# Attention with a gated mix on one core: values of two groups behind the scores of every odd step, out-projections of both in the even steps

## The chip, the cores and the metric

The kernel runs on one core of a Trainium2 chip. The time is that of one execution on the device, in microseconds (us). A core has TensorE (matmuls, PE in the profile; its weight loads are PEld), ScalarE (ACT), VectorE (DVE), GpSimd (POOL) and SyncE (SP, which issues the DMAs here). The engines run side by side, each through its own program in order, and wait for each other by semaphores. Matmuls write to PSUM, which has eight banks of 128 x 512 fp32. ScalarE and VectorE read them from there.

## The reference

The input x has 16 batches of 256 tokens and 128 channels. It is normalised, then goes through causal attention with 16 heads of 64 channels and, beside it, through a gated mix; both are added to x.

```python
xn = layernorm(x)                                # eps 1e-5
qkv = einsum('bse,ehd->bshd', xn, qkv_w) + qkv_b # 16 heads, q, k, v of 64 each
logits = einsum('bqhd,bkhd->bhqk', q, k) / 8     # masked to k <= q
attn = einsum('bhqk,bkhd->bqhd', softmax(logits), v)
a = einsum('bqhd,hde->bqe', attn, out_w) + out_b
xr, xk = (mu * xn + (1 - mu) * xn_prev for mu in (mu_r, mu_k))  # xn_prev: one token earlier
f = sigmoid(xr @ W_r.T) * (square(relu(xk @ W_k.T)) @ W_v.T)
return x + a + f
```

## The kernel before

The work of a batch is four steps, and each step handles one group of four heads (two pairs). The order of all work is written out by hand: each engine's block has a `step_work(s)`, called for steps -4 to 63 by `run`; the last step and what follows it is a function `drain`. A `Step` knows its place t in the batch (0 to 3), and `s.back(n)` is the step n earlier. There is no scheduler: what an engine's `step_work` lists is its order.

Each group goes through a pipeline over several steps:

- Scores (`score_pair`, L482): for each pair of heads four matmuls into `ps_head[k]`, which use 64 rows of the array. VectorE adds the mask and finds the maxima (`top_head`, L734), ScalarE makes the exponentials (`exp_head`, L659), VectorE inverts the sums and VectorE and GpSimd norm (`norm_head`).
- One step later `turn_head` (L496) transposes probs into the same `ps_head[k]`, in three pieces a head; VectorE copies heads 0, 2 and 3 and ScalarE head 1 to `probsT` (`copy_head`).
- Two steps after the scores `pv_work` (L551) multiplies values and `probsT` into the bank `ps_attn`, with 64 columns of the array to a head.
- Three steps after, ScalarE (`attn_hi`, L676) and VectorE (`split_attn`, L773) split the result into a high and a low part, and `out_work` (L509) adds its six matmuls to `ps_out`. Projections with split operands take three matmuls for one product (`split_product`, L421).

Beside these, each step has up to four side jobs (`JOBS`, L39): "qk p" projects the queries and keys of a pair (six matmuls), "v n" values (three matmuls of 512 columns), "xT" transposes the next batch's xn, and "mix_rk" and "mix_v" are the gated mix. They share two banks, `ps_side[0]` and `ps_side[1]`, by turns: job i goes to bank i % 2. TensorE's `side_work` (L428) waits until the engine that reads the job before in its bank is done. For a qk job this is ScalarE, with two activations (L640) and the semaphore `qk_ready`.

TensorE's step is in this order (L562): scores, jobs 0 and 1, the out-projection, job 2, transposes of probs, job 3, values. ScalarE's (L682): split of attn, exp 0, job 0, exp 1, job 1, exp 2, job 2, probsT copy of head 1, exp 3, job 3.

## Time and profile before

| | us |
|---|---|
| median of 3 runs | 506.4 (506.3 to 506.53) |
| the profiled execution | 506.1 |
| its span, first to last instruction | 504.3 |
| TensorE busy | 498.5 (99%) |
| VectorE busy | 433.0 (86%) |
| ScalarE busy | 432.2 (86%) |
| GpSimd busy | 227.5 (45%) |
| TensorE's granted clock, mean | 1.00 (2.4 GHz) |

Busy time is the time in which an engine has an instruction under way. TensorE's matmuls overlap, and their ends are modelled, so a start of one and the start of the next say more than a duration. In a timeline each row has the start in us from the span's start, the time covered, the engine, the source line, the operation, what it writes and reads, and how many instructions it stands for; behind it, in brackets, the idle time before it and what ended it. The DMAs move 8.78 MB in all, 17 GB/s, and are of no concern here.

### The profile page before, as it was taken

What the parts mean: (1) busy time and instruction counts of PE and PEld (TensorE: products, weight loads), DVE (VectorE), ACT (ScalarE), POOL (GpSimd) and SP (SyncE); (2) the same over time, 40 slices, a digit from 0 to 9 for tenths busy, and PEclk for the clock granted to TensorE, in tenths of its full rate; (3) what the DMA queues carried; (4) which work ended last, traced back from release to release, by engine and by line L of the source; (5) the groups of instructions that cost most, each with busy time, mean ns of one, the idle gap of its engine ahead of it and who ended that gap; (6) DMA issues with size and microseconds to landing.
All of it is one profiled execution on the core that took longest, in us unless ns stands there. A gap on an engine that the chain in (4) does not pass through costs nothing.

```text
span 504.3 us, 16411 instructions
## 1 busy us (share of the span) xinstructions
PE 498.5 (99%) x4377; PEld 429.4 (85%) x4377; DVE 433.0 (86%) x2266; ACT 432.2 (86%) x1542; POOL 227.5 (45%) x420
## 2 busy tenths in 40 slices
PE   8999999999999999999999999999999999999997
PEld 7878888888888888888888888888888888888886
DVE  5998898898888888898888988988888988988876
ACT  5898898898898988988988988988989889889884
POOL 5774435354453444425444353544524444254441
DMA  6000000101001010010100001010010100100000
GB/s 213 14 2 2 23 10 0 31 0 31 0 0 31 0 31 0 0 31 0 31 0 21 10 0 31 0 31 0 0 31 0 31 0 0 31 0 21 3 22 12
DMA packets 11599, 8.78 MB, mean 17 GB/s; under 512 B 1472, under 2 KB 11072, under 8 KB 11584
## 3 DMA queue, kind: packets, MB, share of 16 engines
q1 hardware_dynamic: 11008, 8.59, 5.6%
q8 instruction: 7, 0.11, 0.1%
q10 hardware_dynamic: 576, 0.01, 0.1%
q14 instruction: 8, 0.07, 0.0%
HBM read 6.50 MB, written 2.10 MB: 17 GB/s over the span
## 4 chain that ended last, share of the span: by engine, by line
PE 96%; DVE 2%; issue 1%; ACT 1%; DMA 0%; POOL 0%; DVEq 0%; ACTq 0%; POOLq 0%
PE ps_side L424 32%; PE ps_head L492 19%; PE ps_attn L547 18%; PE ps_head L506 17%; PE ps_out L424 9%; PE ps_side L441 1%; DMA x_in<-x 0%; PE ps_side L547 0%; ACT qk L640 0%; DVE scores L741 0%; DVE probsT L767 0%; DVE xn L827 0%; DVE probs L758 0%; PE ps_out L537 0%; ACT probs L664 0%
## 5 line engine op out<-in xcount | busy, mean ns | idle before, releaser
L664 ACT ACTIVATE probs<-scores,neg_top 128x128 f32<-128x128 f32 (+1 forms) x512 | 229.5, 453 | 60.5 <-DVE neg_top L741 60.5
L352 POOL TENSOR_TENSOR probs<-probs,inv_total 128x128 f32<-128x128 f32 (+1 forms) x256 | 124.3, 506 | 232.0 <-DVE inv_total L751 232.0
L741 DVE CUSTOM_DVE_ANT_0 scores<-ps_head,mask 128x128 f32<-128x128 f32 (+1 forms) x512 | 156.9, 353 | 33.0 <-issue 32.9
L640 ACT ACTIVATE qk<-ps_side,bias 128x256 f32<-128x256 f32 x256 | 104.6, 460 | 0.7 <-PE ps_side L424 0.7
L767 DVE COPY probsT<-ps_head 128x384 f32<-128x384 f32 x191 | 97.0, 547 | 7.4 <-PE ps_head L506 4.0
L492 PE MATMUL ps_head<-qk 64*128 64x256 f32 (+1 forms) x1024 | 101.1, 337 | 0.6 <-ACT probsT L674 0.3
L664 ACT ACTIVATION_READ_ACCUMULATOR probs<-scores,neg_top 128x1 f32 x512 | 100.0, 195 | 0.0
L492 PEld LDWEIGHTS ps_head<-qk 64*128 64x128 f32 x1024 | 83.3, 187 | 17.6 <-issue 10.8
L547 PE MATMUL ps_attn<-probsT,v 128*64 128x256 f32 x992 | 94.3, 332 | 0.1
L506 PE MATMUL ps_head<-ident,probs 128*128 128x128 f32 x768 | 94.3, 273 | 0.0
L506 PEld LDWEIGHTS ps_head<-ident,probs 128*128 128x128 f32 x768 | 86.6, 141 | 4.5 <-issue 0.2
L547 PEld LDWEIGHTS ps_attn<-probsT,v 128*64 128x64 f32 x992 | 61.4, 136 | 30.9 <-DVE probsT L767 5.7
L758 DVE TENSOR_SCALAR probs<-probs,inv_total 128x128 f32<-128x128 f32 (+1 forms) x256 | 77.0, 343 | 2.9
L424 PE MATMUL ps_side<-xnT_hi,wq_hi 128*128 128x256 f32 x128 | 42.6, 333 | 0.6 <-ACT qk L640 0.5
L741 DVE DVE_READ_ACCUMULATOR2_ANT neg_top<- 128x1 f32 x512 | 42.6, 83 | 0.0
L770 DVE TENSOR_TENSOR attnT_lo<-ps_attn,attnT_hi 128x512 fp32r<-128x512 f32 x62 | 42.5, 686 | 0.0
L751 DVE RECIPROCAL inv_total<-total 128x2 f32<-128x2 f32 x256 | 40.0, 156 | 0.2 <-ACT probs L664 0.2
L680 ACT CAST attnT_hi<-ps_attn 128x512 fp32r<-128x512 f32 x62 | 36.9, 595 | 1.3 <-PE ps_attn L547 1.1
L424 PE MATMUL ps_out<-attnT_hi,wo_hi 128*128 128x256 f32 x128 | 37.9, 296 | 0.0
L424 PE MATMUL ps_side<-xnT_lo,wk_hi 128*128 128x256 f32 x128 | 36.0, 281 | 0.0
L424 PE MATMUL ps_side<-xnT_lo,wq_hi 128*128 128x256 f32 x128 | 36.0, 281 | 0.0
L424 PE MATMUL ps_out<-attnT_hi,wo_lo 128*128 128x256 f32 x128 | 36.0, 281 | 0.0
(115 smaller groups left out, 861.1 us busy)
## 6 DMA issues: line engine op xcount, KB each, us to landing
x_in<-x SPq DMA_DIRECT2D x16, 128.0 KB, 2.1
x_res<-xT SPq DMA_DIRECT2D x16, 128.0 KB, 2.2
outT<-y SPq DMA_DIRECT2D x16, 128.0 KB, 1.8
wqkv<-qkv_w SPq DMA_DIRECT2D x4, 384.0 KB, 6.0
wo<-out_w SPq DMA_DIRECT2D x1, 512.0 KB, 8.6
mix_wr<-w_r SPq DMA_DIRECT2D x1, 64.0 KB, 7.0
mix_wk<-w_k SPq DMA_DIRECT2D x1, 64.0 KB, 6.4
mix_wv<-w_v SPq DMA_DIRECT2D x1, 64.0 KB, 6.1
```

The costliest lines, as they stand in the source:

```text
L352: last = pool.tensor_tensor(block_probs, block_probs, inv_total[:, k, b:b + 1].to_broadcast([P, width]), ALU.mult)
L424: mm = pe.matmul(out, weights[a], acts[b], start=first and n == 0, stop=last and n == len(parts) - 1)
L492: mm = pe.matmul(ps_head[2 * j + n][:, cols], qk[at, pair, b * P:(b + 1) * P], qk[at, pair, TOKENS:TOKENS + (b + 1) * P], start=True, stop ...
L506: mm = pe.transpose(ps_head[k][:, cols], probs[:, u.t % 2, k, cols], ident[:])
L547: mm = pe.matmul(out[at, queries], v[:, b, h * D:(h + 1) * D], probsT[:, u.t % 2, 2 * j + n, cols], start=(b == 0), stop=(b == QB - 1))
L640: last = act.activation(qk[:, p, cols], out[:, cols], ACT.Identity, bias=bias[:, n, p:p + 1])
L664: last = act.activation(probs[:, s.t % 2, k, cols], scores[:, k, cols], ACT.Exp, bias=neg_top[:, k, b:b + 1], scale=-1.0, accum_out=total[ ...
L741: last = dve.tensor_tensor_reduce(scores[:, k, cols], ps_head[k][:, cols], mask[:, cols], -D ** -0.5, HIGHEST, ALU.add, ALU.min, neg_top[: ...
L751: dve.reciprocal(inv_total[:, k, :], total[:, k, :]).then_inc(inv_done, 1)
L758: last = dve.tensor_scalar(block_probs, block_probs, inv_total[:, k, b:b + 1], None, ALU.mult)
L767: dve.tensor_copy(probsT[:, u.t % 2, k, :], ps_head[k][:, 0:CAUSAL]).then_inc(probsT_dve, 1)
L770: dve.tensor_tensor(attnT_lo[:, u.slot(), cols], out, attnT_hi[:, u.slot(), cols].bitcast(F32), ALU.subtract).then_inc(attnT_split, 1)
```

## The change

Values are made in odd steps only (t 1 and 3, `makes_values`), right behind the scores: first those of the group three steps back, into `ps_attn`, then those of the group two steps back, into `ps_side[1]`. ScalarE splits the first behind exp 0 and the second behind exp 1. The out-projections of both follow in the next even step, behind jobs 0 and 1. `probsT` has four buffers in place of two, and its copies no longer wait for older values.

In an odd step with values TensorE's order is: scores, values, values, job 0, transposes of probs, jobs 1, 2 and 3. In the even ones it is as before, without values and with two out-projections. Since `ps_side[1]` now also holds values, a table `BANKS` says which bank a job has. In step 3 "mix_v" becomes job 3, with no job 2. VectorE's statistics of the next x move to the end of step 1, its normalising to step 2, and its split of x in step 3 behind the four masks. Odd steps before there are values (up to step 1) keep the plain order.

```diff
-        (("qk", 0), ("qk", 1), ("mix_v",)))
+        (("qk", 0), ("qk", 1), None, ("mix_v",)))
+BANKS = ((1, 0, 1, 0), (0, 1, 0, 1), (0, 1, 0, 1), (0, 1, None, 0))
+VALUES_BANK = 1
...
+    def makes_values(self):
+        return self.t % 2 == 1 and self.waiting()[1].batch()
+    def waiting(self):
+        return self.back(3), self.back(2)
+    def made(self):
+        return self.back(4), self.back(3)
...
+        bank = BANKS[self.t][i]
+        here = [n for n in self.jobs_of(bank) if n < i and self.has_job(n)]
+        return (self, here[-1]) if here else self.last_job(bank)
...
+    def follows_values(self, i):
+        first = BANKS[self.t][i] == VALUES_BANK and self.job_before(i)[0] is not self
+        return self.makes_values() and first
...
-        probsT = sb("probsT", [P, 2, GROUP, CAUSAL])
+        probsT = sb("probsT", [P, STEPS, GROUP, CAUSAL])
...
-                out = ps_side[i % 2]
+                out = ps_side[BANKS[s.t][i]]
                 last, n = s.job_before(i)
-                if last.has_job(n):
+                if s.follows_values(i):
+                    wait(pe, attnT_split, s.waiting()[1].groups())
+                elif last.has_job(n):
                     wait(pe, side_free[JOBS[last.t][n][0]], last.job(n))
...
+            def pv_group(u, out):
+                for k in (DVE_HEADS[-1], ACT_HEADS[-1]):
+                    wait(pe, copied(k), u.copies(k))
+                wait(pe, v_ready, u.values())
+                for j in range(PAIRS_PER):
+                    mm = pv_pair(u, j, out, j * TOKENS)
+                mm.then_inc(pv_done, 1)
+            def pv_work(s):
+                first, second = s.waiting()
+                if first.batch():
+                    wait(pe, attnT_split, first.back(1).groups())
+                    pv_group(first, ps_attn)
+                if second.batch():
+                    last, n = s.last_job(VALUES_BANK)
+                    if last.has_job(n):
+                        wait(pe, side_free[JOBS[last.t][n][0]], last.job(n))
+                    pv_group(second, ps_side[VALUES_BANK])
             def step_work(s):
                 if s.batch():
                     for j in range(PAIRS_PER):
                         score_pair(s, j)
-                side_work(s, 0)
-                side_work(s, 1)
-                out_work(s)
-                v_bias_work(s, 0)
-                side_work(s, 2)
-                v_bias_work(s, 1)
+                if s.makes_values():
+                    pv_work(s)
+                    side_work(s, 0)
+                    for k in range(GROUP):
+                        turn_head(s, k)
+                    side_work(s, 1)
+                    side_work(s, 2)
+                    side_work(s, 3)
+                else:
+                    side_work(s, 0)
+                    side_work(s, 1)
+                    if s.t % 2 == 0:
+                        for u in s.made():
+                            out_work(u)
+                    v_bias_work(s, 0)
+                    side_work(s, 2)
+                    v_bias_work(s, 1)
+                    for k in range(GROUP):
+                        turn_head(s, k)
+                    side_work(s, 3)
+                if s.number() == -2:
+                    products_of_zeros(WARM_UP[1])
...
+                u3, u2, u1, u0 = s.back(3), s.back(2), s.back(1), s
+                for j in range(PAIRS_PER):
+                    score_pair(s, j)
+                pe.wait_ge(attnT_split, u3.back(1).groups())
+                pv_group(u3, ps_attn)
+                pe.wait_ge(qk_ready, s.count(PAIRS, PAIRS))
+                pv_group(u2, ps_side[1])
+                side_work(s, 3)
...
+                out_work(u3)
+                pv_group(u1, ps_attn)
...
+            def step_with_values(s):
+                first, second = s.waiting()
+                exp_head(s, 0)
+                attn_hi(first, ps_attn)
+                exp_head(s, 1)
+                attn_hi(second, ps_side[VALUES_BANK])
+                side_work(s, 0)
+                exp_head(s, 2)
+                copy_head(s, 1)
+                side_work(s, 1)
+                exp_head(s, 3)
+                side_work(s, 2)
+                side_work(s, 3)
...
+            def normalise(s):
+                if s.t == (1 if s.first_input() else 2) and s.batch(1):
...
                 mix_work(s)
+                statistics(s)
+                normalise(s)
...
+            def step_with_values(s):
+                first, second = s.waiting()
+                top_head(s, 0)
+                invert_head(s.back(1), 3)
+                top_head(s, 1)
+                top_head(s, 2)
+                top_head(s, 3)
+                split_x(s)
+                split_attn(first, ps_attn)
+                invert_head(s, 0)
+                norm_head(s, 0)
+                invert_head(s, 1)
+                split_attn(second, ps_side[VALUES_BANK])
+                copy_head(s, 0)
+                copy_head(s, 2)
+                copy_head(s, 3)
+                invert_head(s, 2)
+                late_work(s)
+                statistics(s)
+                norm_head(s, 2)
```

What the order of TensorE's program is around the scores of a step 1, before: the values of one group (L547, into `ps_attn`), then the scores (L492, into `ps_head`), then the first projection.

```order
L547 MATMUL ps_attn<-probsT,v 64x256 x2
L547 MATMUL ps_attn<-probsT,v 64x128 x2
L547 MATMUL ps_attn<-probsT,v 64x256 x2
L547 MATMUL ps_attn<-probsT,v 64x128 x2
L265 REGISTER_ALU
L492 MATMUL ps_head<-qk 128x256 x2
L492 MATMUL ps_head<-qk 128x128 x2
L265 REGISTER_ALU
L492 MATMUL ps_head<-qk 128x256 x2
L492 MATMUL ps_head<-qk 128x128 x2
L265 REGISTER_ALU
L424 MATMUL ps_side<-xnT_hi,wq_hi 128x256
```

After, with the scores at L523 and the values at L577:

```order
L523 MATMUL ps_head<-qk 128x256 x2
L523 MATMUL ps_head<-qk 128x128 x2
L577 MATMUL ps_attn<-probsT,v 64x256 x2
L577 MATMUL ps_attn<-probsT,v 64x128 x2
L577 MATMUL ps_attn<-probsT,v 64x256 x2
L577 MATMUL ps_attn<-probsT,v 64x128 x2
L294 REGISTER_ALU
L577 MATMUL ps_side<-probsT,v 64x256 x2
L577 MATMUL ps_side<-probsT,v 64x128 x2
L577 MATMUL ps_side<-probsT,v 64x256 x2
L577 MATMUL ps_side<-probsT,v 64x128 x2
L294 REGISTER_ALU
```

The values moved from ahead of the scores to behind them, and a second group's stand behind the first, in a `ps_side` bank.

The end of step 1 on TensorE, with buffer numbers and the semaphores each row waits for. Before, the last transposes of probs (L506) stand ahead of mix_rk's six matmuls in `ps_side1`, and values behind them.

```order
L506 MATMUL ps_head3<-ident,probs 128x128 [waits masked_done]
L506 MATMUL ps_head3<-ident,probs 128x128 x2
L265 REGISTER_ALU
L424 MATMUL ps_side1<-x_mix_hi,mix_w0_hi 128x256 [waits x_mix_split,mix_w_split,qk_ready]
L424 MATMUL ps_side1<-x_mix_lo,mix_w0_hi 128x256
L424 MATMUL ps_side1<-x_mix_hi,mix_w0_lo 128x256
L424 MATMUL ps_side1<-x_mix_hi,mix_w1_hi 128x256
L424 MATMUL ps_side1<-x_mix_lo,mix_w1_hi 128x256
L424 MATMUL ps_side1<-x_mix_hi,mix_w1_lo 128x256
L547 MATMUL ps_attn<-probsT,v 64x256 [waits v_ready,attnT_split,probsT_act,probsT_dve]
```

After, ahead of mix_rk: the end of qk 5 in `ps_side1` and the whole of qk 6 in `ps_side0` (L453).

```order
L453 MATMUL ps_side1<-xnT_hi,wk_hi 128x256
L453 MATMUL ps_side1<-xnT_lo,wk_hi 128x256
L453 MATMUL ps_side1<-xnT_hi,wk_lo 128x256
L294 REGISTER_ALU
L453 MATMUL ps_side0<-xnT_hi,wq_hi 128x256 [waits xnT_split,qk_ready]
L453 MATMUL ps_side0<-xnT_lo,wq_hi 128x256
L453 MATMUL ps_side0<-xnT_hi,wq_lo 128x256
L453 MATMUL ps_side0<-xnT_hi,wk_hi 128x256
L453 MATMUL ps_side0<-xnT_lo,wk_hi 128x256
L453 MATMUL ps_side0<-xnT_hi,wk_lo 128x256
L294 REGISTER_ALU
L453 MATMUL ps_side1<-x_mix_hi,mix_w0_hi 128x256 [waits x_mix_split,mix_w_split,qk_ready]
```

Job 1 (qk 5) and job 2 (qk 6) moved from ahead of the transposes to behind them; mix_rk's wait for `qk_ready` is the one for qk 5, whose bank it takes.

The start of step 1 on ScalarE. Before: the split of attn (L680), exp 0 (L664), qk 4 (L640), exp 1.

```order
L680 CAST attnT_hi<-ps_attn 128x512 [waits pv_done]
L265 REGISTER_ALU
L265 REGISTER_ALU [waits masked_done]
L664 ACTIVATE probs,total<-scores,neg_top 128x128 [waits turned]
L664 ACTIVATE probs,total<-scores,neg_top 128x256
L265 REGISTER_ALU
L640 ACTIVATE qk<-ps_side0,bias 128x256 [waits side_qk_done]
L640 ACTIVATE qk<-ps_side0,bias 128x256
L265 REGISTER_ALU
L664 ACTIVATE probs,total<-scores,neg_top 128x128 [waits turned,masked_done]
L664 ACTIVATE probs,total<-scores,neg_top 128x256
```

After: exp 0 (L705), the first split (L720), exp 1, the second split, qk 4 (L681).

```order
L705 ACTIVATE probs,total<-scores,neg_top 128x128 [waits turned]
L705 ACTIVATE probs,total<-scores,neg_top 128x256
L294 REGISTER_ALU
L720 CAST attnT_hi<-ps_attn 128x512 [waits pv_done]
L294 REGISTER_ALU
L705 ACTIVATE probs,total<-scores,neg_top 128x128 [waits turned,masked_done]
L705 ACTIVATE probs,total<-scores,neg_top 128x256
L720 CAST attnT_hi<-ps_side1 128x512 [waits pv_done]
L294 REGISTER_ALU
L681 ACTIVATE qk<-ps_side0,bias 128x256 [waits side_qk_done]
L681 ACTIVATE qk<-ps_side0,bias 128x256
```

The split moved from ahead of exp 0 to behind it, and the second one stands ahead of qk 4.

## Rows read from the trace of the kernel before

**Rows 1.** The page: busy shares of TensorE, and the chain by engine
```profile
PE 498.5 (99%) x4377; PEld 429.4 (85%) x4377; DVE 433.0 (86%) x2266; ACT 432.2 (86%) x1542; POOL 227.5 (45%) x420
...
PE 96%; DVE 2%; issue 1%; ACT 1%; DMA 0%; POOL 0%; DVEq 0%; ACTq 0%; POOLq 0%
```

**Rows 2.** TensorE's timeline, one batch: start us, us, what
```profile
244.51 1.58 PE L492 MATMUL ps_head<-qk 64*128 64x256 f32 x16
...
259.61 1.58 PE L492 MATMUL ps_head<-qk 64*128 64x256 f32 x16
...
261.11 0.39 PE L424 MATMUL ps_side<-xnT_hi,wq_hi 128*128 128x256 f32 x1
...
261.93 0.28 PE L424 MATMUL ps_side<-xnT_hi,wq_hi 128*128 128x256 f32 x1
...
264.06 1.47 PE L506 MATMUL ps_head<-ident,probs 128*128 128x128 f32 x12
265.29 0.36 PE L424 MATMUL ps_side<-x_mix_hi,mix_w_hi 128*128 128x256 f32 x1
...
266.17 1.52 PE L547 MATMUL ps_attn<-probsT,v 128*64 128x256 f32 x16
267.62 1.58 PE L492 MATMUL ps_head<-qk 64*128 64x256 f32 x16
...
275.11 1.58 PE L492 MATMUL ps_head<-qk 64*128 64x256 f32 x16
```

**Rows 3.** TensorE's timeline in the drain
```profile
490.57 1.52 PE L547 MATMUL ps_side<-probsT,v 128*64 128x256 f32 x16
492.02 0.38 PE L424 MATMUL ps_side<-k_act_hi,mix_w_hi 128*128 128x256 f32 x1
...
497.73 0.87 PE L547 MATMUL ps_side<-probsT,v 128*64 128x256 f32 x8
498.40 0.85 PE L547 MATMUL ps_head<-probsT,v 128*64 128x256 f32 x8
499.18 0.39 PE L424 MATMUL ps_out<-attnT_hi,wo_hi 128*128 128x256 f32 x1
```

**Rows 4.** The waits: who for whom, us in total, times, longest us
```profile
PEld ps_out L424 <- DVE attnT_lo L770: 2.7, 16, 0.2
```

**Rows 5.** ScalarE's timeline, steps 0 and 1 of that batch
```profile
257.90 0.48 ACT L674 COPY probsT<-ps_head 128x384 f32<-128x384 f32 x1
258.27 0.42 ACT L664 ACTIVATE probs<-scores,neg_top 128x128 f32<-128x128 f32 x1
...
259.72 0.59 ACT L680 CAST attnT_hi<-ps_attn 128x512 fp32r<-128x512 f32 x1
261.34 0.41 ACT L664 ACTIVATE probs<-scores,neg_top 128x128 f32<-128x128 f32 x1 [1.03 <-DVE neg_top L741]
...
262.23 0.81 ACT L640 ACTIVATE qk<-ps_side,bias 128x256 f32<-128x256 f32 x2
262.94 0.39 ACT L664 ACTIVATE probs<-scores,neg_top 128x128 f32<-128x128 f32 x1
```

**Rows 6.** The timeline of the first batch: ScalarE, then TensorE behind it
```profile
18.15 0.81 ACT L640 ACTIVATE qk<-ps_side,bias 128x256 f32<-128x256 f32 x2
...
19.02 0.39 PE L424 MATMUL ps_side<-xnT_hi,wq_hi 128*128 128x256 f32 x1 [0.47 <-ACT qk L640]
19.24 0.28 PE L424 MATMUL ps_side<-xnT_lo,wq_hi 128*128 128x256 f32 x1
```

**Rows 7.** The timeline of step 2 of the first batch: TensorE, ScalarE
```profile
28.50 1.52 PE L547 MATMUL ps_attn<-probsT,v 128*64 128x256 f32 x16
...
28.62 0.49 ACT L674 COPY probsT<-ps_head 128x384 f32<-128x384 f32 x1
```

**Rows 8.** The timeline of step 2 of that batch: TensorE, VectorE
```profile
272.04 1.47 PE L506 MATMUL ps_head<-ident,probs 128*128 128x128 f32 x12
...
272.57 1.68 DVE L767 COPY probsT<-ps_head 128x384 f32<-128x384 f32 x3 [0.22 <-PE ps_head L506]
```

More of the change, by code:

```diff
@@ L114, in has_job @@
     def has_job(self, i):
-        return i < len(JOBS[self.t]) and self.batch(self.ahead(i))
+        return JOBS[self.t][i] is not None and self.batch(self.ahead(i))
+    def makes_values(self):
[4 more added lines that the diff above has]
+        return self.back(4), self.back(3)
     def job(self, i):
@@ L120, in job, with jobs_of, last_job @@
         return self.count(per, per * self.ahead(i) + at + 1)
+    def jobs_of(self, bank):
+        return [n for n in range(STEPS) if BANKS[self.t][n] == bank]
     def job_before(self, i):
-        if i >= 2 and self.has_job(i - 2):
-            return self, i - 2
+        bank = BANKS[self.t][i]
+        here = [n for n in self.jobs_of(bank) if n < i and self.has_job(n)]
+        return (self, here[-1]) if here else self.last_job(bank)
+    def last_job(self, bank):
         s = self.back(1)
-        return s, max(n for n in range(len(JOBS[s.t])) if n % 2 == i % 2)
+        return s, s.jobs_of(bank)[-1]
+    def follows_values(self, i):
+        first = BANKS[self.t][i] == VALUES_BANK and self.job_before(i)[0] is not self
+        return self.makes_values() and first
 def build(nc, x, xT, qkv_w, qkv_b, out_w, out_b, w_r, w_k, w_v, mu_r, mu_k, outT):
@@ L547, in pv_pair @@
                         mm = pe.matmul(out[at, queries], v[:, b, h * D:(h + 1) * D],
-                                       probsT[:, u.t % 2, 2 * j + n, cols], start=(b == 0), stop=(b == QB - 1))
+                                       probsT[:, u.t, 2 * j + n, cols], start=(b == 0), stop=(b == QB - 1))
                 return mm
-            def pv_work(s, out=ps_attn):
-                u = s.back(2)
-                if u.batch():
-                    for k in (DVE_HEADS[-1], ACT_HEADS[-1]):
-                        wait(pe, copied(k), u.copies(k))
-                    wait(pe, v_ready, u.values())
-                    wait(pe, attnT_split, u.back(1).groups())
-                    for j in range(PAIRS_PER):
-                        mm = pv_pair(u, j, out, j * TOKENS)
-                    mm.then_inc(pv_done, 1)
+            def pv_group(u, out):
[15 more added lines that the diff above has]
+                    pv_group(second, ps_side[VALUES_BANK])
             def step_work(s):
@@ L672, in copy_head, with attn_hi, plain_step @@
                     wait(act, turned, u.heads(k))
-                    wait(act, pv_done, u.back(2).groups())
-                    act.copy(probsT[:, u.t % 2, k, :], ps_head[k][:, 0:CAUSAL]).then_inc(probsT_act, 1)
-            def attn_hi(s):
-                u = s.back(3)
+                    act.copy(probsT[:, u.t, k, :], ps_head[k][:, 0:CAUSAL]).then_inc(probsT_act, 1)
+            def attn_hi(u, out):
                 if u.batch():
                     wait(act, pv_done, u.groups())
-                    act.copy(attnT_hi[:, u.slot(), :], ps_attn[:]).then_inc(attnT_hi_done, 1)
-            def step_work(s):
-                attn_hi(s)
+                    act.copy(attnT_hi[:, u.slot(), :], out[:]).then_inc(attnT_hi_done, 1)
+            def plain_step(s):
                 exp_head(s, 0)
@@ L765, in copy_head @@
                     wait(dve, turned, u.heads(k))
-                    wait(dve, pv_done, u.back(2).groups())
-                    dve.tensor_copy(probsT[:, u.t % 2, k, :], ps_head[k][:, 0:CAUSAL]).then_inc(probsT_dve, 1)
+                    dve.tensor_copy(probsT[:, u.t, k, :], ps_head[k][:, 0:CAUSAL]).then_inc(probsT_dve, 1)
             def attn_lo(u, out, cols):
@@ L791, in mix_work, with statistics @@
                     last.then_inc(mix_done, 1)
+            def statistics(s):
                 if s.t == 1 and s.batch(1):
@@ L829, in late_work @@
                     last.then_inc(xn_done, 1)
+            def late_work(s):
                 if s.t == 2 and s.batch(-1):
```

103 lines of the change are left out of this document (40 added, 63 removed).

## The prediction

> **What bounds the kernel now.** I read the page's busy shares and its chain first. TensorE is busy for 99% of the span, 96% of the chain lies on it, and no other engine is above 86% [rows 1]. A busy TensorE can still hide waits, so I then read its timeline over one batch, block by block. A batch is four steps, and from the scores of one step 3 to the next it takes 275.11 - 244.51 = 30.60 us [rows 2]. Sixteen such batches are 490 of the 504 us, so a change is worth what it does to these 30.60 us, about 15 times, plus its two ends.
>
> A block's length here is the distance to the start of the next block. In step 1: scores 1.50, first projection 0.82 (six matmuls), transposes of probs 1.23, mix_rk 0.88, values 1.45 [rows 2]. A job of six matmuls behind other projections takes 0.71 (0.82 less the slower first matmul, which takes 0.22 to the next one where the others take 0.12 [rows 6]).
>
> I read ScalarE's and VectorE's timelines last: they do not bound the kernel, but they free the PSUM banks that TensorE writes next.
>
> **The change, part by part.** TensorE issues the same matmuls as before. Only their neighbours, and the time at which banks come free, differ.
>
> 1. *Values behind values.* In 31 odd steps (3 to 63) two groups of values now stand together. In the drain before, a group stood behind scores and took 492.02 - 490.57 = 1.45 [rows 3], as behind transposes or projections, so moving it behind the scores alone gives nothing. What gives is that a second group follows at once. A group's first half took 0.67 and its second, followed by another kind of matmul, 0.78 [rows 3]. A half between two halves is not shown. It is bounded by 0.67 and, as the 0.78 holds a change of kind that I put at about 0.13, by 0.65. Two groups then take 0.67 + 0.67 + 0.67 + 0.78 = 2.79 down to 0.67 + 0.65 + 0.65 + 0.78 = 2.75, against 2 x 1.45 = 2.90. I take 2.76, 0.14 less, nearer the second, since the first half starts behind another kind too: 31 x 0.14 = **-4.3** (bounds -3.4 and -4.6).
>
> 2. *The out-projection's wait.* Before, it waited for VectorE's attnT_lo in the same step: 2.7 us in 16 times, 0.17 each [rows 4], idle time of the weight loads that the matmuls follow. Now both splits are made in an odd step and used in the next even one, a whole block of scores later. The wait goes and nothing is late in its place: **-2.7** (bound -1.6, if 0.07 of each was slack that the matmuls did not feel).
>
> 3. *Other changes of kind.* Scores now follow projections or transposes, where they followed values; values no longer follow these. Each costs about 0.1 either way, and I count them as **0** (bounds -0.1 and +0.1 a batch, 1.5 us).
>
> 4. *The last job of step 1.* This is the edit that costs. Before, four projections of a step were spread: two behind the scores, one behind the out-projection, one behind the transposes. Now three stand in a row behind the transposes of step 1: qk 5 into ps_side1, qk 6 into ps_side0, mix_rk into ps_side1 again. mix_rk has to wait until ScalarE has emptied qk 5, with only qk 6 (0.71) between them. Worked from the start of step 1's scores:
> - scores to 1.50, values to 1.50 + 1.33 = 2.83 and 4.27, qk 4 to 5.09, transposes to 6.32, qk 5 to 7.10 (0.78), qk 6 to 7.81 [rows 2].
> - ScalarE: exp 0 starts at 1.73 and takes 0.89; the first split of attn cannot start before the first values end, 2.83 + 0.11 = 2.94 (in the trace it starts 0.11 behind the next block's start), and takes 0.48 (0.59 less the 0.11 by which neighbours overlap); exp 1 to 4.31; the second split from 4.38 to 4.86; qk 4's last matmul starts at 4.97 and ends at 5.25, so its copy starts near 5.30 and takes 0.71; exp 2 to 6.90, probsT copy (0.37) to 7.27 [rows 2, 5]. ScalarE arrives at qk 5 just as it is ready.
> - qk 5's last matmul starts 0.12 before 7.10, ends 0.28 later at 7.26, and its two activations (0.81 to 0.82 together) run from about 7.32 to 8.13. In the trace TensorE starts 0.06 after such a pair ends: 18.15 + 0.81 = 18.96, and 19.02 [rows 6]. So mix_rk starts near 8.19, not at 7.81: 0.38 of gap. Behind the gap its first matmul takes 0.22 instead of 0.12 [rows 6], 0.10 more.
> - 0.48 a batch, in the 15 batches whose step 1 has values (steps 5 to 61): **+7.2** (bounds 0.43 to 0.55, if ScalarE arrives later, 6.5 to 8.3).
>
> No other bank is short. In step 3 qk 1 is followed by mix_v, which takes the other bank, emptied at 5.30 + 0.71 = 6.01 as in step 1; in even steps two out-projections (12 matmuls, 1.42) lie between two uses of a bank. The second values of step 3 need ps_side1 free of xT; ScalarE reads xT last in step 2, and they ask for it only 2.83 into step 3. POOL's var_eps now waits for statistics at the end of step 1 and has one norm queued behind it, which TensorE needs four blocks into step 2. VectorE's split of x goes behind its four masks, and qk 0 asks for it behind scores and two groups of values. All of these are hidden by that work of TensorE's; if the cover were gone, each would cost its own length, some 0.4 to 0.7 a batch, about the size of the bank wait.
>
> 5. *First batch.* Step 2 had values between its x transposes and the scores of step 3. They go to step 3, so the scores could start at 28.50, but ScalarE's probsT copy ends at 28.62 + 0.49 = 29.11 and they start some 0.05 later, near 29.15 [rows 6, 7]: **+0.65**. The drain has the same blocks in the same order but one group of values earlier: 0.
>
> Sum: -4.3 - 2.7 + 0 + 7.2 + 0.65 = +0.85. The profiled execution took 506.1 us (span 504.3), 0.3 under the median of 506.4; from the median, and with the thin margins below costing rather more than nothing, I say **507.3**.
>
> **Rivals.** Within 0.2% (1.0 us) I could not tell a difference from none.
>
> A. *No wait at mix_rk.* ScalarE empties qk 5 before qk 6 is through. Price: the +7.2 goes, 507.3 - 7.2 = **500.1**. Against it stand the 0.81 for two activations, longer than qk 6's 0.71, before any latency [rows 5, 6]; for it, that these prologue rows are my only sight of the wait. The Trainium skill (Perfetto Trace Analysis, Optimizing Tensor Performance) holds that matmul groups should rotate through banks so that the emptying of one overlaps the next group's matmuls. The three jobs do rotate, so by that rule the emptying is covered and A holds; by the rows two banks are one too few.
>
> B. *Scores wait for VectorE's last probsT copy.* In step 2 only the x transposes stand between the transposes of probs and the next scores, once the values have left. VectorE's three copies ended at 272.57 + 1.68 = 274.25, 2.21 behind the transposes' start at 272.04, and TensorE sees that 0.06 later, at 2.27 [rows 6, 8]. The scores came 275.11 - 272.04 = 3.07 behind that start, and come at 3.07 - 1.45 = 1.62 without the values; their second pair, which asks for the last copy, at 1.62 + 0.75 = 2.37 (half of 1.50) [rows 2, 8]. The margin is 0.10. If the copies are 0.3 late, it costs 0.20 and 0.10 for the slower start, 15 times: +4.5, **511.8**. It decides from 0.10 of lateness on. For it: VectorE now has xn and the masks ahead of the copies in step 2. Against: before the change it stood idle for 0.22 ahead of them, waiting for TensorE [rows 8].
>
> C. *Warm starts are worth more than I see,* half as much again on all 31 pairs and a cheaper entry into scores: -3, **504.3**.
>
> **Numbers.** My forecast 0.60, A 0.12, B 0.15, C 0.13. The forecast's own range is 505.8 to 509 (terms 1, 3 and 4 at their ends, not all together). Split at the 1.0 us bound it gives slower 0.30, same 0.28, faster 0.02. With B all slower, A all faster, and C two thirds faster: faster 0.23, same 0.32, slower 0.45. The range takes in B and C and leaves most of A: 502.5 to 511.5.
>
> **What the new profile would show.** Batch period 30.60 - 0.28 - 0.17 + 0.48 = 30.63; scores to scores in step 1 about 9.1, in step 2 6.8, in step 3 7.5, in step 0 7.2. On TensorE an idle of about 0.4 before x_mix_hi matmuls, released by ScalarE's qk, 15 times. No wait for attnT_lo. Values of 32 matmuls in about 2.77. Scores of step 3 of the first batch released by ScalarE's probsT. I am wrong if mix_rk shows no idle (A), if scores show repeated waits for probsT (B), or if two groups take under 2.7 (C).

## The result, and the profile of the changed kernel

The changed kernel takes 510.66 us (median of 4 runs, 510.56 to 510.77) against 506.35 us before (4 runs, 506.21 to 506.53). The ratio is 1.0085, with a 95% interval of 1.0068 to 1.0103. It is 4.3 us slower. The forecast was 507.3 us, slower by 0.9. Its sign came true, but 510.66 lies 1.7 above the forecast's own range of 505.8 to 509, and inside only the wide one of 502.5 to 511.5, which was drawn to take in the rivals. 3.4 us of the loss were not seen.

The page of the changed kernel, in the lines that answer to [rows 1]:

```profile
span 508.8 us, 16163 instructions
PE 499.2 (98%) x4377; PEld 434.2 (85%) x4377; DVE 446.0 (88%) x2266; ACT 436.6 (86%) x1542; POOL 224.2 (44%) x420
PE 86%; ACT 8%; issue 3%; DVE 2%; POOL 0%; ACTq 0%; DVEq 0%; POOLq 0%
```

TensorE's count of matmuls is the same 4377 and its busy time grew by only 0.7 us, while the span grew by 4.5. The last line is the chain that ended last: ScalarE's part of it rose from 1% to 8%, and what waited for nothing visible from 1% to 3%. Something on ScalarE now releases TensorE, again and again. TensorE's waits (us in total, times, longest) name it:

```profile
PE ps_side L453 <- ACT qk L681: 4.1, 17, 0.5
...
PE ps_head L523 <- ACT probsT L715: 1.0, 2, 0.7
```

The first line is the forecast wait for the bank: 15 of the 17 are at mix_rk, two in the first batch. Nothing else in this list comes more than twice, so the rest of the loss has to be read from the timeline. TensorE's blocks in the batch from 245.38 on (start us, us, what), steps 3, 0 and 1:

```profile
245.38 1.58 PE L523 MATMUL ps_head<-qk 64*128 64x256 f32 x16
246.89 1.52 PE L577 MATMUL ps_attn<-probsT,v 128*64 128x256 f32 x16
248.24 1.47 PE L577 MATMUL ps_side<-probsT,v 128*64 128x256 f32 x16
249.69 0.36 PE L453 MATMUL ps_side<-xnT_hi,wq_hi 128*128 128x256 f32 x1
...
252.95 1.73 PE L523 MATMUL ps_head<-qk 64*128 64x256 f32 x16
254.61 0.39 PE L453 MATMUL ps_side<-xnT_hi,wq_hi 128*128 128x256 f32 x1
...
260.38 1.58 PE L523 MATMUL ps_head<-qk 64*128 64x256 f32 x16
261.88 1.52 PE L577 MATMUL ps_attn<-probsT,v 128*64 128x256 f32 x16
263.23 1.47 PE L577 MATMUL ps_side<-probsT,v 128*64 128x256 f32 x16
264.63 0.39 PE L453 MATMUL ps_side<-xnT_hi,wq_hi 128*128 128x256 f32 x1
...
268.07 0.28 PE L453 MATMUL ps_side<-xnT_hi,wk_lo 128*128 128x256 f32 x1
268.58 0.39 PE L453 MATMUL ps_side<-x_mix_hi,mix_w_hi 128*128 128x256 f32 x1 [0.22 <-ACT qk L681]
...
269.49 1.58 PE L523 MATMUL ps_head<-qk 64*128 64x256 f32 x16
```

The next batch begins at 276.25, so a batch takes 276.25 - 245.38 = 30.87 us, against 30.60 before [rows 2]. The same distances, step by step:

| | step 3 | step 0 | step 1 | step 2 | batch |
|---|---|---|---|---|---|
| forecast | 7.5 | 7.2 | 9.1 | 6.8 | 30.63 |
| measured | 7.57 | **7.43** | 9.11 | 6.76 | 30.87 |

Three steps came as forecast and step 0 is 0.2 too long. Where its time goes is in the scores: to the next block they take 254.61 - 252.95 = 1.66, and 1.50 or 1.51 everywhere else in the batch. The bank wait itself is in the last rows: qk 6's last matmul starts at 268.07, and the first of mix_rk at 268.58, where neighbours stand 0.12 apart.

The ledger for this batch: values -0.25 (a pair takes 264.63 - 261.88 = 2.75 in step 1 and 249.69 - 246.89 = 2.80 in step 3, against 2 x 1.45), the out-projection's wait -0.16 (in step 0, by block lengths), mix_rk +0.49 (0.39 of wait, and 0.10 for the slower first matmul), scores of step 0 +0.15. That is +0.23 of the measured +0.27. The other 0.04 is what is left of larger changes both ways: the transposes of step 3 went from 1.40 to 1.23, mix_v from 0.36 to 0.45, and each first projection behind transposes takes 0.08 more than behind projections.

For the total, the scores of the first step 3 and of the last (step 63), in the kernel before and then in the changed one:

```profile
29.95 1.36 PE L492 MATMUL ps_head<-qk 64*128 64x256 f32 x12
...
489.06 1.58 PE L492 MATMUL ps_head<-qk 64*128 64x256 f32 x16
```
```profile
29.35 1.58 PE L523 MATMUL ps_head<-qk 64*128 64x256 f32 x16 [0.68 <-ACT probsT L715]
...
492.01 1.79 PE L523 MATMUL ps_head<-qk 64*128 64x256 f32 x16
```

Between them lie fifteen batches: 459.11 us before, 462.66 after, 3.55 more or 0.24 a batch (two of them have ordinary or nearly ordinary scores in step 0). The first scores came 0.60 earlier, where a group of values of 1.45 had left from ahead of them: +0.85. Behind the last ones, 508.8 - 492.01 = 16.79 stand against 504.3 - 489.06 = 15.24, 1.55 more, of which 2.75 - 1.45 = 1.30 is the group that moved there and 0.21 the scores (the next block starts at 493.73, so 1.72 where 1.51 stood). Together 3.55 - 0.60 + 1.55 = 4.5, the difference of the spans.

### The profile page after: what moved, and what is told of

Read it like the earlier page. It is cut to its first block, busy times and chain, and to the rows that moved or that the text cites. A ratio compares the mean times of both kernels' runs of the same rounds, so it can differ in the third digit from the quotient of the medians.

```text
span 508.8 us, 16163 instructions
## 1 busy us (share of the span) xinstructions
PE 499.2 (98%) x4377; PEld 434.2 (85%) x4377; DVE 446.0 (88%) x2266; ACT 436.6 (86%) x1542; POOL 224.2 (44%) x420
## 4 chain that ended last, share of the span: by engine, by line
PE 86%; ACT 8%; issue 3%; DVE 2%; POOL 0%; ACTq 0%; DVEq 0%; POOLq 0%
PE ps_side L453 28%; PE ps_head L523 18%; PE ps_head L537 12%; PE ps_out L453 9%; PE ps_attn L577 9%; PE ps_side L577 8%; ACT probs L705 4%; ACT qk L681 3%; ACT probsT L715 1%; PE ps_attn L444 1%; PE ps_side L472 1%; DVE probsT L824 1%; DVE probs L815 0%; ACT attnT_hi L720 0%; DVE scores L798 0%
## 5 line engine op out<-in xcount | busy, mean ns | idle before, releaser
L705 ACT ACTIVATE probs<-scores,neg_top 128x128 f32<-128x128 f32 (+1 forms) x512 | 228.8, 451 | 55.2 <-DVE neg_top L798 55.2
L798 DVE CUSTOM_DVE_ANT_0 scores<-ps_head,mask 128x128 f32<-128x128 f32 (+1 forms) x512 | 152.8, 353 | 23.9 <-issue 23.9
L681 ACT ACTIVATE qk<-ps_side,bias 128x256 f32<-128x256 f32 x256 | 106.0, 466 | 5.6 <-PE ps_side L453 4.9
L523 PE MATMUL ps_head<-qk 64*128 64x256 f32 (+1 forms) x1024 | 103.4, 339 | 1.3 <-ACT probsT L715 1.0
L523 PEld LDWEIGHTS ps_head<-qk 64*128 64x128 f32 x1024 | 84.9, 186 | 21.1 <-DVE probsT L824 5.1
L705 ACT ACTIVATION_READ_ACCUMULATOR probs<-scores,neg_top 128x1 f32 x512 | 99.0, 193 | 0.0
L815 DVE TENSOR_SCALAR probs<-probs,inv_total 128x128 f32<-128x128 f32 (+1 forms) x256 | 86.4, 380 | 2.9
L577 PE MATMUL ps_attn<-probsT,v 128*64 128x256 f32 (+1 forms) x512 | 48.7, 332 | 0.1
L577 PE MATMUL ps_side<-probsT,v 128*64 128x256 f32 x504 | 46.4, 326 | 0.0
L453 PE MATMUL ps_side<-xnT_hi,wq_hi 128*128 128x256 f32 x128 | 44.7, 349 | 0.6 <-ACT qk L681 0.5
L577 PEld LDWEIGHTS ps_attn<-probsT,v 128*64 128x64 f32 x512 | 31.7, 136 | 13.3 <-DVE probsT L824 0.3
L577 PEld LDWEIGHTS ps_side<-probsT,v 128*64 128x64 f32 x504 | 33.0, 137 | 9.2 <-issue 0.2
L453 PE MATMUL ps_out<-attnT_hi,wo_hi 128*128 128x256 f32 x128 | 36.3, 283 | 0.0
L453 PE MATMUL ps_out<-attnT_hi,wo_lo 128*128 128x256 f32 x128 | 36.1, 282 | 0.0
L453 PE MATMUL ps_side<-xnT_hi,wq_lo 128*128 128x256 f32 x128 | 36.1, 282 | 0.0
L453 PE MATMUL ps_out<-attnT_lo,wo_hi 128*128 128x256 f32 x128 | 36.1, 282 | 0.0
```

Of the source, the lines that this page charges most:

```text
L453: mm = pe.matmul(out, weights[a], acts[b], start=first and n == 0, stop=last and n == len(parts) - 1)
L523: mm = pe.matmul(ps_head[2 * j + n][:, cols], qk[at, pair, b * P:(b + 1) * P], qk[at, pair, TOKENS:TOKENS + (b + 1) * P], start=True, stop ...
L577: mm = pe.matmul(out[at, queries], v[:, b, h * D:(h + 1) * D], probsT[:, u.t, 2 * j + n, cols], start=(b == 0), stop=(b == QB - 1))
L681: last = act.activation(qk[:, p, cols], out[:, cols], ACT.Identity, bias=bias[:, n, p:p + 1])
L705: last = act.activation(probs[:, s.t % 2, k, cols], scores[:, k, cols], ACT.Exp, bias=neg_top[:, k, b:b + 1], scale=-1.0, accum_out=total[ ...
L798: last = dve.tensor_tensor_reduce(scores[:, k, cols], ps_head[k][:, cols], mask[:, cols], -D ** -0.5, HIGHEST, ALU.add, ALU.min, neg_top[: ...
```

## The experiments

Two questions were open. Is the wait at mix_rk worth the forecast 7.2 us, and what can take it away? And what lengthens the scores of step 0?

### Covering the waits with an out-projection

Even steps now hold two out-projections. The first of them reads values that were ready long before, so it may go into the odd step ahead. The first kernel puts it between qk 6 and mix_rk in step 1, as cover for ScalarE's emptying of the bank; the second puts it at the end of step 3, ahead of the long scores of step 0; the third does both.

```diff
                     side_work(s, 2)
+                    if s.covers() and s.t == 1:
+                        out_work(s.back(3))
                     side_work(s, 3)
+                    if s.covers() and s.t == 3:
+                        out_work(s.back(3))
```

`covers()` is true for step 1, step 3 or both, and the even step behind such a one leaves that out-projection out.

> The changed kernel, with the first group's out-projection (six matmuls, 0.71) moved from the next even step to step 1, between qk 6 and mix_rk; nothing else. My theory: in the changed kernel mix_rk loses 0.49 a batch because its bank is still being emptied of qk 5 (gap 0.39, and 0.10 for the slow first matmul). With 0.71 of other work in between the wait is covered: 15 x 0.49 = 7.3 off 510.7, so 503.3, and a step 1 of 9.11 + 0.71 - 0.49 = 9.33 with mix_rk right behind. Rival: mix_rk waits for its own operand (x_mix, GpSimd) or for ScalarE's overall pace; then a different part of the gap stays, or ScalarE passes it on to the next scores, and the time is within 2 of 510.7. The scores of step 0 stay at 1.66.

Measured: 510.97 us, ratio 1.0089 (1.0073 to 1.0106).

> The changed kernel, with the first group's out-projection moved to the end of step 3, between mix_v and the scores of the next step 0. My theory: the scores of step 0 take 1.66 in place of 1.51 because their second pair waits for qk 1, whose copy ScalarE ends only 0.1 to 0.2 before that pair's natural start; with 0.71 more ahead of the scores the wait is met early and they take 1.51: about 14 x 0.15 = 2.1 off 510.7, 508.5. Rival: they are slower for another reason (the kind of matmul ahead of them, VectorE's probsT copy, traffic in PSUM); then they stay at 1.66 or so and the time stays at 510.7. mix_rk's gap stays.

Measured: 515.87 us, ratio 1.0185 (1.0168 to 1.0202).

> The changed kernel with both moves: an out-projection ahead of mix_rk in step 1, and one at the end of step 3. My theory: the two waits are independent, so the gains add: 510.7 - 7.3 - 2.1 = 501.3, a batch of 30.87 - 0.49 - 0.15 = 30.23 with no idle on TensorE. Rival (ScalarE or VectorE is the true bound of the changed kernel, at 86% and 88%): covering TensorE's waits moves them elsewhere, and less than half of the sum comes, 506 or more.

Measured: 516.56 us, ratio 1.0202 (1.0185 to 1.022).

All three totals missed, and yet the local effects were there. With the cover in step 1, mix_rk no longer waits: step 1 takes 9.33 with an out-projection of 0.71 more in it, so 0.49 went. With the cover in step 3, the scores of step 0 are back at 1.51. The gain was given back one step later. The timeline of the first of these kernels, TensorE at the end of step 2, then ScalarE:

```profile
182.93 0.38 PE L475 MATMUL ps_side<-ident,xn 128*128 128x128 f32 x2
183.79 1.58 PE L526 MATMUL ps_head<-qk 64*128 64x256 f32 x16 [0.48 <-ACT probsT L722]
```
```profile
183.16 0.48 ACT L722 COPY probsT<-ps_head 128x384 f32<-128x384 f32 x1
```

From the x transposes to the next scores it is now 183.79 - 182.93 = 0.86, against 0.31 in the changed kernel: 0.55 lost, of which the values of step 3 give back 0.05 (the second group takes 1.40 where it took 1.45). The scores wait for ScalarE's probsT copy, which ends at 183.16 + 0.48 = 183.64. TensorE's list of waits has this for the three kernels, in their order, each in its own fence:

```profile
PE ps_head L526 <- ACT probsT L722: 8.4, 17, 0.7
```
```profile
PE ps_head L526 <- ACT probsT L722: 7.3, 17, 0.7
```
```profile
PE ps_head L526 <- ACT probsT L722: 14.7, 32, 0.7
```

Once a batch with one out-projection moved, twice with both. I had treated the out-projection as free to move. It is not: in even steps the second one is itself the cover under which ScalarE gets through its queue before the next scores. In the changed kernel ScalarE's copy in step 2 ended at 275.48 + 0.48 = 275.96, only 0.29 ahead of the scores at 276.25, and a block of 0.71 was taken from ahead of them. A step that TensorE could finish sooner waits for ScalarE instead. In the second kernel the same happens in step 0, whose last block grows from 0.88 to 1.38.

### A bank of its own for mix_rk

The same wait, taken away without moving any matmul: mix_rk's result goes to ps_attn, which is free in step 1 once the first split of the values is done.

```diff
-BANKS = ((1, 0, 1, 0), (0, 1, 0, 1), (0, 1, 0, 1), (0, 1, None, 0))
+BANKS = ((1, 0, 1, 0), (0, 1, 0, 2), (0, 1, 0, 1), (0, 1, None, 0))
-        ps_side = [bank("ps_side0"), bank("ps_side1")]
+        ps_side = [bank("ps_side0"), bank("ps_side1"), ps_attn]
```

The waits follow: mix_rk for the first split, the values of step 3 for the reader of mix_rk.

> The changed kernel with mix_rk's result in the bank ps_attn (free since the first split of attn) instead of ps_side1; the order of all engines is unchanged. My theory (the bank is what is waited for): the gap ahead of mix_rk goes without anything in between, 510.7 - 7.3 = 503.3, the same as with the out-projection as cover. Rival (operand or ScalarE's pace): the gap of 0.39 stays, 510.7. The values of step 3 now wait for ScalarE's r_tanh and k_relu from two steps earlier, long done in either theory.

Measured: 503.34 us, ratio 0.9939 (0.9923 to 0.9956). Step 1 of this kernel, TensorE:

```profile
264.71 0.28 PE L453 MATMUL ps_side<-xnT_hi,wk_lo 128*128 128x256 f32 x1
264.82 0.28 PE L453 MATMUL ps_attn<-x_mix_hi,mix_w_hi 128*128 128x256 f32 x1
```

mix_rk follows qk 6 after 0.11, and step 1 takes 8.62 instead of 9.11. The kernel is 510.66 - 503.34 = 7.3 us faster than the changed one, which is 15 x 0.49. This settles the first question: the wait at mix_rk turned the change from a gain into a loss. The Trainium skill (Perfetto Trace Analysis, Optimizing Tensor Performance) wants independent matmul groups to rotate through PSUM banks, so that one is emptied beneath the next one's matmuls. These runs agree once the rotation is long enough: three jobs in a row over two banks waited, and over three they did not.

The scores of step 0 remained at 1.66 here, so they are a second cause, independent of the first.

### The scores of step 0

In the changed kernel, ScalarE's copy of qk 1, which the second pair of these scores needs, and TensorE's first matmuls behind the time at which it is done:

```profile
252.70 0.84 ACT L681 ACTIVATE qk<-ps_side,bias 128x256 f32<-128x256 f32 x2
```
```profile
253.76 0.49 PE L523 MATMUL ps_head<-qk 64*128 64x256 f32 x2
```

(The second row is from a narrow stretch, which cuts the block at the first matmul of the second pair.) ScalarE is done at 252.70 + 0.84 = 253.54, and the second pair begins at 253.76, 0.22 later. The pair also asks for VectorE's probsT copies, but those ended at 252.86, before the scores began. At mix_rk it was different:

```profile
267.68 0.84 ACT L681 ACTIVATE qk<-ps_side,bias 128x256 f32<-128x256 f32 x2
```

ScalarE was done at 268.52, and the matmul began at 268.58, 0.06 later.

The two waits stand in different places in TensorE's program as built, the list of instructions that the source is turned into. mix_rk's is on the matmul itself. That of the scores is on a register instruction, behind which come another register instruction with the wait for probsT, and then the matmul. The experiment adds to the kernel with the bank of its own one moved line: the wait for qk stands last, so that the matmul carries it.

```diff
                 pair = PAIRS_PER * s.t + j
-                wait(pe, qk_ready, s.count(PAIRS, pair + 1))
                 before = s.back(2)
...
                         wait(pe, masked_done, s.back(1).heads(k))
+                wait(pe, qk_ready, s.count(PAIRS, pair + 1))
```

> The kernel with mix_rk in ps_attn (503.3), with the waits ahead of each pair of scores in another order: qk_ready last, so that in step 0 it stands on the second pair's first matmul itself and no longer on a register instruction with a second wait behind it. My theory: the 0.15 that the scores of step 0 lose (1.66 for 1.51) is the way through the queue behind a wait that is met late: ScalarE ends qk 1 at 0.59 of those scores, their second pair could start at 0.65 to 0.75 and starts at 0.81. With the wait on the matmul it starts some 0.06 after ScalarE ends: 1.51 to 1.55, 14 x 0.10 to 0.15 off, 501.3 to 502.0. Rival: they are slow because ScalarE's and TensorE's accesses or mix_v ahead of them slow them, and the order of waits changes nothing: 503.3.

Measured: 501.11 us, ratio 0.9894 (0.9877 to 0.9911). Step 0, ScalarE, then TensorE:

```profile
248.44 0.84 ACT L690 ACTIVATE qk<-ps_side,bias 128x256 f32<-128x256 f32 x2
```
```profile
248.69 1.58 PE L529 MATMUL ps_head<-qk 64*128 64x256 f32 x16
250.20 0.39 PE L453 MATMUL ps_side<-xnT_hi,wq_hi 128*128 128x256 f32 x1
```

ScalarE ends 249.28 - 248.69 = 0.59 behind the scores' start, as in the changed kernel (253.54 - 252.95), and the scores take 1.51 again. A narrow stretch shows the second pair:

```profile
249.45 0.60 PE L529 MATMUL ps_head<-qk 64*128 64x256 f32 x4
```

It starts 249.45 - 248.69 = 0.76 behind the first, where in the changed kernel it was 0.81. So the data was there 0.17 ahead of need (0.76 - 0.59), and the place of the wait delayed the pair by 0.05; the other 0.10 is the slower first matmul behind a gap, as in [rows 6]. By time the gain is 503.34 - 501.11 = 2.2 us; by blocks 0.15 in 13 batches and 0.08 in another, where ScalarE was done 0.07 earlier, less 0.07 in the last batch: 2.0. The Trainium skill (Perfetto Trace Analysis, Per-engine timelines) says that a sequencer-only instruction waits in the sequencer, which fetches the next one only afterwards, while a matmul is pushed into a queue and waits there. The 0.22 and the 0.06 above agree with this.

The last batch shows it a second time, the other way about. It stands outside the loop, so its waits compare with constants and no register instruction holds them. There the built program of the changed kernel has the second pair's wait for qk on the matmul, behind one instruction with the waits for probsT. With the line moved, the wait for qk is on that one instruction ahead of the matmul. The changed kernel, ScalarE, then TensorE:

```profile
468.76 0.84 ACT L681 ACTIVATE qk<-ps_side,bias 128x256 f32<-128x256 f32 x2
```
```profile
469.02 1.58 PE L523 MATMUL ps_head<-qk 64*128 64x256 f32 x16
470.53 0.38 PE L453 MATMUL ps_side<-xnT_hi,wq_hi 128*128 128x256 f32 x1
```

The same place with the line moved:

```profile
460.20 1.65 PE L529 MATMUL ps_head<-qk 64*128 64x256 f32 x16
461.78 0.39 PE L453 MATMUL ps_side<-xnT_hi,wq_hi 128*128 128x256 f32 x1
```

ScalarE is done 0.58 behind the scores' start in both (468.76 + 0.84 = 469.60 and 459.94 + 0.84 = 460.78), nearly as in the loop, and the scores take 1.51 in the first and 1.58 in the second. So data that comes at this time costs nothing when the wait is on the matmul, 0.07 when it is on one instruction directly ahead of it, and 0.15 when it is on a register instruction with a second waiting one behind it. What counts is the place in the built program, not in the source.

This kernel beats both of the others: 5.3 us under the one before, which took 506.35 to 506.43 us beside every experiment.

### Is the second out-projection really the cover?

The first three kernels had both waits in them. Here the same move, out-projection from step 2 to step 1, is made in the best kernel, where there is nothing left for it to cover in step 1.

> The same kernel (501.1), with the first group's out-projection moved from step 2 to step 1 ahead of mix_rk, where it now covers nothing. My theory: in step 2 the two out-projections are what gives ScalarE the time for exp 2, job 2 and the probsT copy of head 1, for which the next scores wait; with one of them gone the scores of step 3 wait 0.54 a batch, as in the first run of this kind: 15 x 0.54 = +8.1, 509.2. Rival (that wait came from step 1's own changed order, and ScalarE catches up once mix_rk waits for nothing): within 1 of 501.1.

Measured: 508.08 us, ratio 1.0034 (1.0021 to 1.0046), 7.0 us above the best kernel. TensorE at the end of step 2, then VectorE and ScalarE:

```profile
181.87 0.38 PE L481 MATMUL ps_side<-ident,xn 128*128 128x128 f32 x2
182.68 1.58 PE L532 MATMUL ps_head<-qk 64*128 64x256 f32 x16 [0.43 <-DVE probsT L840]
```
```profile
181.09 1.68 DVE L840 COPY probsT<-ps_head 128x384 f32<-128x384 f32 x3
```
```profile
182.10 0.48 ACT L731 COPY probsT<-ps_head 128x384 f32<-128x384 f32 x1
```

From the x transposes to the scores it is 0.81 instead of 0.31: 0.50 a batch, 15 times, of which the values of step 3 give back 0.04. The profile puts the wait down to VectorE, but by the program the first pair asks only for the first of VectorE's three copies, done near 181.65, and for ScalarE's, which ends at 182.10 + 0.48 = 182.58, 0.10 ahead of the scores. VectorE's last copy (182.77) is asked for by the second pair, 0.75 later. So it is ScalarE that holds them. This answers why the second out-projection has to be in the even step. In this order ScalarE lets step 2 end after 6.54 us, and with one out-projection TensorE's blocks would add up to 6.76 - 0.71 = 6.05.

### What two groups of values side by side are worth

To undo the neighbourhood alone, the first projection of the odd steps goes between the two groups, on TensorE and on ScalarE.

```diff
                     pv_group(first, ps_attn)
+                side_work(s, 0)
                 if second.batch():
...
-                    side_work(s, 0)
```

> The kernel with mix_rk in ps_attn (503.3), with job 0 of the odd steps put between the two groups of values, on ScalarE likewise ahead of the second split: TensorE changes from values to projections and back, where it went from values to values. My theory (two groups side by side save a drain): each of the 30 odd steps loses 0.13 between the values and up to 0.2 in all with the slower first projection, less the 0.1 of the entry that job 0 had before: 30 x 0.13 to 0.2 = +3.9 to +6, 507.2 to 509.3, if no wait comes with it. Rival (the place of values behind the scores is what saves, not their being side by side): no change, 503.3.

Measured: 538.1 us, ratio 1.0627 (1.0609 to 1.0645), on top of the kernel with the bank of its own. This run does not answer the question, since another wait came in. In step 3 the moved projection asks for VectorE's split of x, which is not there yet:

```profile
PE ps_side L453 <- DVE xnT_lo L886: 19.0, 15, 1.3
```

Step 1, where this wait does not occur, was longer by 9.14 - 8.62 = 0.52. The clean version makes the move in step 1 only, on top of the best kernel:

> The fastest kernel so far (mix_rk in ps_attn, qk_ready waited for on the matmul; 501.1), with job 0 between the two groups of values in step 1 only, where no operand of it is late. It gives TensorE two changes of kind more a batch. My theory from the step 1 of the run that had this in all odd steps: 4.80 from the first values to the end of the transposes becomes 5.29, so 15 x 0.49 = +7.3, 508.4. Rival (what that run lost it lost by the wait for xnT_lo alone, and the neighbours of a block of values do not matter): 501.1.

Measured: 508.43 us, ratio 1.004 (1.0026 to 1.0054), 7.3 us above the best kernel. TensorE in step 1:

```profile
168.62 1.52 PE L583 MATMUL ps_attn<-probsT,v 128*64 128x256 f32 x16
170.07 0.39 PE L453 MATMUL ps_side<-xnT_hi,wq_hi 128*128 128x256 f32 x1
...
170.97 1.52 PE L583 MATMUL ps_side<-probsT,v 128*64 128x256 f32 x16
172.43 1.53 PE L543 MATMUL ps_head<-ident,probs 128*128 128x128 f32 x12
173.91 0.39 PE L453 MATMUL ps_side<-xnT_hi,wq_hi 128*128 128x256 f32 x1
```

No row here shows a wait, and the run before has the same lengths in both odd steps (transposes 1.48), though its step 3 runs 1.3 later against the other engines, so a hidden wait is unlikely. The values take 1.45 and 1.46 instead of 1.35 and 1.40, the projection 0.90 instead of 0.82, and the transposes, now behind values, 1.48 instead of 1.23: together 0.49, 15 times 7.3. The neighbourhood of blocks is worth more than the 0.14 of the pair itself.

### The out-projection's wait in the kernel before

VectorE splits the values in step 0 behind four masks. Here, in the kernel before, the split goes ahead of the masks of head 1.

```diff
                 invert_head(u, 3)
+                if s.t == 0:
+                    split_attn(s)
                 top_head(s, 1)
-                split_attn(s)
+                if s.t != 0:
+                    split_attn(s)
```

> The kernel before, with VectorE's split of attn in step 0 put ahead of the mask of head 1 instead of behind it; nothing else. It measures what the wait of the out-projection is worth by itself. My theory: the projections and the out-projection of step 0 lose 0.17 to it (0.06 of gap, 0.11 in slower matmuls), 16 times: 506.4 - 2.7 = 503.7. Rival: the mask of head 1 is now 0.6 later, ScalarE's exp 1 with it, and another wait (job 2's bank, the transposes) takes the place: 506 or more.

Measured: 504.55 us, ratio 0.9968 (0.9955 to 0.998), 6 runs. Step 0 went from 8.15 to 8.02, so taking the wait away this way is worth 0.13 a batch, 1.8 us in all. But the wait that the forecast had read, [rows 4], is still there:

```profile
PEld ps_out L424 <- DVE attnT_lo L770: 2.5, 15, 0.2
...
269.79 0.19 PEld L424 LDWEIGHTS ps_out<-attnT_hi,wo_hi 128*128 128x128 f32 x1 [0.17 <-DVE attnT_lo L770]
```

It stands in step 2, and it costs nothing there, since that out-projection takes 0.72 with it, as any six matmuls do. The one that costs is in step 0 and is in no list of waits. In the kernel before, VectorE, then TensorE:

```profile
253.80 0.68 DVE L770 TENSOR_TENSOR attnT_lo<-ps_attn,attnT_hi 128x512 fp32r<-128x512 f32 x1
```
```profile
254.37 0.28 PE L424 MATMUL ps_side<-xnT_hi,wk_lo 128*128 128x256 f32 x1
254.54 0.39 PE L424 MATMUL ps_out<-attnT_hi,wo_hi 128*128 128x256 f32 x1
254.76 0.28 PE L424 MATMUL ps_out<-attnT_lo,wo_hi 128*128 128x256 f32 x1
```

The split ends at 254.48 and the first matmul starts 0.06 later, 0.17 behind its neighbour where 0.12 is usual, and the next one is 0.22 behind it. The first two blocks after the scores take 1.58 + 0.82 = 2.40 there, and 2.24 without the wait, 0.16 less; job 2 behind them took 0.02 to 0.03 more. The wait stands in the 14 batches of the loop, not in 16.

## Why the prediction was right, and where it was wrong

- **The bound** was read rightly: TensorE bounds both kernels, and its block lengths account for the result.
- **Step 1, values,** has its mechanism right, size near: 0.25 a batch measured against 0.28, over 31 pairs 3.9 us against 4.3. A pair in step 1 has the forecast 2.75, a pair in step 3 is 2.80.
- **Step 2, the out-projection's wait,** went, and none came in its place. Its size (0.16 a batch) is near the 0.17 that was read, but by coincidence: that was read from a row that stands in step 2 and costs nothing. It comes in 14 batches, not 16, so the term of 2.7 was too large; 1.8 to 2.2 is what the runs bear out.
- **Step 3, other changes of kind,** stood near 0, but by changes of up to 0.17 that cancel. No row stood behind the price of 0.1 for each, and it was too low: two more of them cost 0.49 together.
- **Step 4, mix_rk,** held: 0.49 a batch against 0.48, and the own bank gave 7.3 us back against 7.2.
- **"No other bank is short", and the sentence that all other waits are hidden,** is the step that failed. It went through the banks and through VectorE and POOL, and forgot that the scores of step 0 read qk 1. In the kernel before, TensorE was through with qk 1 long before these scores:

```profile
247.42 0.28 PE L424 MATMUL ps_side<-xnT_hi,wk_lo 128*128 128x256 f32 x1
...
251.46 1.58 PE L492 MATMUL ps_head<-qk 64*128 64x256 f32 x16
```

  An out-projection, mix_v, the transposes and values stood between them, 251.46 - 247.54 = 3.92. Now only mix_v does, 252.95 - 252.50 = 0.45. ScalarE's copy ends 0.59 behind the scores' start, 0.17 before the second pair needs it, and because of the place of the wait that is too late. It cost 0.15 in 13 batches and 0.08 in another, 2.0 us, over half of the 3.4 that were not seen.
- **Step 5, the ends:** +0.85 in the first batch against 0.65, and the last scores, put at 0, cost 0.21. There VectorE's last probsT copy ended at 492.74, and the second pair began at 492.88, 0.87 behind the first where 0.75 is usual.
- **The rest of what was not seen:** by spans the loss is 4.5 against the sum of 0.85, 3.65 more. Of this 2.0 are the scores of step 0, 0.5 the out-projection's wait, 0.4 the values, 0.4 the ends and 0.2 mix_rk; about 0.1 I can't place.

The first batch's wait is the one forecast. Its scores start at 29.35, 0.68 idle, behind ScalarE's probsT copy, which ends at 28.72 + 0.48 = 29.20.

**The rivals.** A fell: mix_rk waits, in every batch. B fell for the changed kernel: the scores wait for probsT twice at their start, and once, in the drain, at their second pair. In the loop VectorE's copies ended at 275.16 + 1.68 = 276.84 and the second pair came at 277.00, 0.16 later, which is the forecast margin of 0.10 plus the 0.06 of latency. What the first three experiments and the one without the cover ran into is a near relative that the prediction has only for the first batch: the first pair waits for ScalarE's copy. C fell: a pair never took under 2.7. So the sign was right for the forecast's reason, mix_rk. The sum of +0.85 was small against its terms, though, so that the sign came out needed some luck, and over half of the loss that was not seen came from a wait that neither the forecast nor a rival had.

What stays open is what is left of the other blocks, 0.04 in the batch shown, and why a wait costs 0.07 in one place and 0.15 in the other, beyond that fewer instructions lie between it and the matmul.

## What to carry to other kernels

When blocks are moved on the engine that bounds the kernel, list for each block that moved away what it had covered, for every operand of the next block, and not only for the banks. If a bank is late, give it another bank before moving work under the wait: the work that is moved may be covering something else, and here each such move gave back all that it gained, or more. Where an operand is only just in time, see to it that the built program has its wait on the matmul itself, and the earlier ones ahead of it. Look there and not only in the source: the same moved line did this inside the loop and undid it behind the loop.

## What the runs showed of the hardware that I had not expected

- A wait whose data came 0.17 us ahead of need cost 0.15 us each time when it stood on a register instruction with another one behind it, and nothing on the matmul. On one instruction directly ahead of the matmul it cost 0.07 us (last batch, 1.58 against 1.51).
- An idle of 0.17 in the list of waits of the weight loads can be free: it was there with an ordinary block length of 0.72, and the out-projection's wait that did cost was in no list. A wait for several semaphores can be put down to the wrong engine: VectorE was named where ScalarE's copy ended last of those asked for.
- Two more changes between kinds of matmul cost 0.49 us in one step, with no wait shown; half of this was in the transposes, 1.48 behind values and 1.23 behind a projection.
